# Graph attention: the masked logits and the weighted one-hots on ScalarE, the sums added in the accumulator

**Profiler page.** How to read it: one execution, slowest core, us unless ns; L and a number is a source line. 1 busy time by engine, 2 the same in 40 slices (tenths; PEclk the granted TensorE clock), 3 DMA queues, 4 the chain that set the end, 5 groups by cost and what they waited for, 6 DMA issues and landing times. The chain is left out here.

```text
span 8707.3 us, 149806 instructions
## 1 busy us (share of the span) xinstructions
PE 5796.7 (67%) x27481; PEld 4535.9 (52%) x27482; DVE 5510.9 (63%) x17380; ACT 1699.3 (20%) x7422; POOL 5982.3 (69%) x5787
## 2 busy tenths in 40 slices
PE   0499304444348889846667558888687887677876
PEld 0133103333214444435555457887577777577776
DVE  9999402222257777646666667777577777577776
ACT  0000000000011111112222113333233333233333
POOL 5888767777407777527777547777477777477774
PEclk9999755555567777778888767666667677577776
DMA  1000011111301111313333312222322223222223
GB/s 66 5 5 5 6 46 52 52 52 52 40 14 51 51 51 52 40 54 98 98 98 99 72 42 49 49 49 50 38 51 51 51 50 50 40 50 50 50 50 39
DMA packets 230748, 428.73 MB, mean 49 GB/s; under 512 B 99004, under 2 KB 136217, under 8 KB 229657
## 3 DMA queue, kind: packets, MB, share of 16 engines
q0 software_dynamic: 198080, 391.01, 19.5%
q1 hardware_dynamic: 32201, 31.52, 1.1%
q10 hardware_dynamic: 144, 3.41, 0.1%
HBM read 401.07 MB, written 24.49 MB: 49 GB/s over the span
## 5 line engine op out<-in xcount | busy, mean ns | idle before, releaser
L513 POOL DMA_INDIRECT gat_rows<-gat_table,gat_index x2496 | 2598.6, 1041 | 1074.8 <-issue 738.0
L513 POOL DMA_INDIRECT equivariant_rows<-equivariant_table,equivariant_index x832 | 812.7, 977 | 532.8 <-ACT equivariant_index L525 286.9
L513 POOL DMA_INDIRECT attention_rows<-attention_table,attention_index x832 | 856.7, 1030 | 436.5 <-issue 251.7
L351 POOL DMA_INDIRECT edges_by_receiver<-record,index x781 | 922.3, 1181 | 314.6 <-issue 237.7
L575 PE MATMUL gat_sums<-gat_rows,gat_weighted 128*125 128x129 f32 x4992 | 1060.7, 382 | 19.1 <-DVE gat_weighted L1837 11.3
L575 PE MATMUL gin_sums<-gin_rows,gin_onehot 128*125 128x128 f32 x1664 | 430.6, 439 | 933.7 <-DMA gin_rows<-in_x,gin_index 933.7
L1720 PE MATMUL gat_turned_bank<-ident,gat_other 128*125 128x128 f32 x2496 | 592.4, 375 | 666.9 <-DVE gat_other L1767 664.1
L575 PEld LDWEIGHTS gat_sums<-gat_rows,gat_weighted 128*125 128x125 f32 x4992 | 971.9, 287 | 71.2 <-DVE gat_weighted L1837 69.9
L513 POOL DMA_INDIRECT gin_rows<-in_x,gin_index x832 | 787.8, 947 | 275.5 <-issue 238.2
L575 PEld LDWEIGHTS gin_sums<-gin_rows,gin_onehot 128*125 128x125 f32 x1664 | 368.7, 326 | 995.6 <-DMA gin_rows<-in_x,gin_index 995.6
L1736 PEld LDWEIGHTS gat_terms_bank<-node_terms,gat_turned 125*128 125x128 f32 x4992 | 853.2, 257 | 0.0
(11 more groups left out here) (347 smaller groups left out, 10607.0 us busy)
## 6 DMA issues: line engine op xcount, KB each, us to landing
gat_rows<-gat_table,gat_index POOLq DMA_INDIRECT x2496, 2.6
gin_rows<-in_x,gin_index POOLq DMA_INDIRECT x832, 2.5
equivariant_rows<-equivariant_table,equivariant_index POOLq DMA_INDIRECT x832, 2.5
attention_rows<-attention_table,attention_index POOLq DMA_INDIRECT x832
edges_by_receiver<-record,index POOLq DMA_INDIRECT x782
records<-edges_by_receiver SPq DMA_DIRECT2D x1, 6656.0 KB, 18.5
gat_table<-h SPq DMA_DIRECT2D x6, 571.3 KB
edges_by_receiver<-records SPq DMA_DIRECT2D x1, 3328.0 KB, 18.9
```

Source lines behind the costliest of these rows:

```text
L351: pool.indirect_dma_start(out=table[:, :], out_offset=bass.IndirectOffsetOnAxis(ap=index[:, k % 2, c:c + 1], axis=0), in_=record[:, k % 2, ...
L513: pool.indirect_dma_start(out=rows[:, j, :], out_offset=None, in_=table, in_offset=bass.IndirectOffsetOnAxis(ap=index[:, j:j + 1], axis=0))\
```

**Old kernel.**

- median of three runs: 8705.71 us (8689.63 to 8713.2)
- profiled execution: 8708.63 us, span 8707.3 us
- TensorE matmul: 5796.7 us busy (67%)
- GpSimd: 5982.3 us busy (69%)
- VectorE: 5510.9 us busy (63%)
- ScalarE: 1699.3 us busy (20%)

**Task.**

```python
def _gat_conv(x, src, dst, ea, W, a_src, a_dst, We, a_edge, bias):
    n = x.shape[0]
    loops = jnp.arange(n, dtype=src.dtype)
    s = jnp.concatenate([src, loops])
    d = jnp.concatenate([dst, loops])
    ea_full = jnp.concatenate([ea, jnp.broadcast_to(ea.mean(0), (n, ea.shape[1]))], 0)
    h = x @ W
    al_s = h @ a_src
    al_d = h @ a_dst
    al_e = ea_full @ We @ a_edge
    alpha = jax.nn.leaky_relu(al_s[s] + al_d[d] + al_e, 0.2)
    amax = jax.ops.segment_max(alpha, d, num_segments=n)
    ex = jnp.exp(alpha - amax[d])
    denom = jax.ops.segment_sum(ex, d, num_segments=n)
    coef = ex / (denom[d] + 1e-16)
    return jax.ops.segment_sum(h[s] * coef[:, None], d, num_segments=n) + bias
```

**Change tried.** The masked logits and the weighted one-hots move from VectorE, one operation each for a group, to ScalarE, four activations each. They are computed from `other` as `FAR * other + source` and as `-weight * other + weight`; a new small activation makes `minus_weight`. The ring `run` goes: VectorE scales the accumulator's own block and adds to it, for which it reads the block's number into a register, and ScalarE's `store` copies only the running maxima. The lags of the stages change with it.

```diff
@@ scalar engine
+            def mask(k, s, used):
+                act.wait_ge(source_ready, made(k))
+                act.wait_ge(masked_turned, free(k, 2))
+                for j in range(GROUP):
+                    last = act.activation(masked[:, s % 2, j, :], other[:, s, j, :], ACT.Identity, scale=FAR,
+                                          bias=source[:, s % RING, j:j + 1])
+                last.then_inc(masked_ready, 1)
+
             def exponentials(k, s, used):
                 act.wait_ge(shift_ready, made(k))
+                act.wait_ge(weighted_ready, free(k, 2))
                 act.activation(weight[:, s % 2, :], weight[:, s % 2, :], ACT.Exp).then_inc(exp_ready, 1)
+                act.wait_ge(exp_ready, made(k))
+                act.nop(nofuse=True)
+                act.activation(minus_weight[:, s % 2, :], weight[:, s % 2, :], ACT.Copy, scale=-1.0)\
+                    .then_inc(negated, 1)
+
+            def weigh(k, s, used):
+                act.wait_ge(negated, made(k))
+                act.nop(nofuse=True)
+                act.wait_ge(summed, free(k, 2))
+                for j in range(GROUP):
+                    last = act.activation(weighted[:, s % 2, j, :], other[:, s, j, :], ACT.Identity,
+                                          scale=minus_weight[:, s % 2, j:j + 1], bias=weight[:, s % 2, j:j + 1])
+                last.then_inc(weighted_ready, 1)
 
             def store(k, s, used):
...
                     if p == 0:
-                        act.wait_ge(added, made(k))
+                        act.wait_ge(top_ready, made(k))
                         act.nop(nofuse=True)
                     act.wait_ge(*((stored, free(k, 1)) if p == 0 else (first_stored, made(k))))
                     act.nop(nofuse=True)
-                    act.copy(m.acc[:, ds(b, 1), 0:D + 1], run[:, s % RING, p, :])
                     act.copy(m.top[:, ds(b, 1)], m.node_terms[:, ds(k * GROUP_PAIRS + (p + 1), 1), 0])\
                         .then_inc(first_stored if p == 0 else stored, 1)
-                                   (3, turn_over), (8, store), (6, exponentials), (5, scales)], DEEP)
+                                   (4, mask), (7, weigh), (3, turn_over), (7, store), (5, scales), (6, exponentials)], DEEP)
@@ vector engine
-            def mask(k, s, used):
-                wait(source_ready, made(k))
-                wait(masked_turned, free(k, 2))
-                dve.scalar_tensor_tensor(masked[:, s % 2, :, :], other[:, s, :, :], FAR,
-                                         source[:, s % RING, :].unsqueeze(2).to_broadcast([SLOTS, GROUP, LANES]),
-                                         ALU.mult, ALU.add).then_inc(masked_ready, 1)
...
-            def weigh(k, s, used):
-                wait(exp_ready, made(k))
-                wait(summed, free(k, 2))
-                dve.scalar_tensor_tensor(weighted[:, s % 2, :, :], other[:, s, :, :], 0.0,
-                                         weight[:, s % 2, :].unsqueeze(2).to_broadcast([SLOTS, GROUP, LANES]),
-                                         ALU.is_equal, ALU.mult).then_inc(weighted_ready, 1)
+            def read(p):
+                def stage(k, s, used):
+                    block_of[p] = dve.value_load(m.receiver_block[0:1, ds(k * GROUP_PAIRS + p, 1)], min_val=0,
+                                                 max_val=BLOCKS - 1)
+                return stage
 
             def add_first(k, s, used):
...
-                wait(stored, free(k))
-                dve.scalar_tensor_tensor(run[:, s % RING, 0, :], run[:, (s - 1) % RING, GROUP_PAIRS - 1, :],
-                                         scale[:, s % RING, 0:1], sums_of_pair(s % 2, 0), ALU.mult, ALU.add)\
-                    .then_inc(first_added, 1)
+                run = m.acc[:, ds(block_of[0], 1), 0:D + 1]
+                dve.scalar_tensor_tensor(run, run, scale[:, s % RING, 0:1], sums_of_pair(s % 2, 0).unsqueeze(1), ALU.mult,
+                                         ALU.add).then_inc(first_added, 1)
...
-                (1, sources), (2, find), (0, match), (2, add_al_d), (3, edge_sums), (1, mask), (2, rectify_found),
-                (3, edge_alphas), (4, weigh), (2, run_top), (3, shifts), (5, add_first), (2, drops),
+                (1, sources), (2, find), (0, match), (2, add_al_d), (5, read(0)), (3, edge_sums), (5, read(1)),
+                (2, rectify_found), (3, edge_alphas), (2, run_top), (3, shifts), (5, add_first), (2, drops),
                 (5, add_second)], DEEP)
```

More of the change, by code:

```diff
@@ L1629, in gat_messages @@
          with_al_d, found_alpha, top_ready, first_drop, drop_ready, scale_ready, terms_spread, edge_sum, edge_alpha,
-         shift_ready, exp_ready, weighted_ready, summed, first_added, added, first_stored, stored,
+         shift_ready, exp_ready, negated, weighted_ready, summed, first_added, added, first_stored, stored,
          cleared) = (
@@ L1635, in gat_messages @@
                 "scale_ready", "terms_spread", "edge_sum", "edge_alpha", "shift_ready", "exp_ready",
-                "weighted_ready", "summed", "first_added", "added", "first_stored", "stored",
+                "negated", "weighted_ready", "summed", "first_added", "added", "first_stored", "stored",
                 "cleared"))
@@ L1646, in gat_messages @@
         alpha = ph.sbuf("alpha", [SLOTS, 2, GROUP])
-        weight = ph.sbuf("weight", [SLOTS, 2, GROUP])
+        weight, minus_weight = (ph.sbuf(n, [SLOTS, 2, GROUP]) for n in ("weight", "minus_weight"))
         top = ph.sbuf("top", [LANES, 2, GROUP_PAIRS])
@@ L1650, in gat_messages @@
         scale = ph.sbuf("scale", [LANES, RING, GROUP_PAIRS])
-        run = ph.sbuf("run", [LANES, RING, GROUP_PAIRS, D + 1])
         turned_bank = ph.psum("turned_bank", [128, GROUP, SLOTS])
@@ L1667, in _ @@
         def _(act):
-            for s in (index_ready, turned_ready, scale_ready, exp_ready, first_stored, stored):
+            for s in (index_ready, masked_ready, turned_ready, scale_ready, exp_ready, negated, weighted_ready,
+                      first_stored, stored):
                 act.sem_inc(s, CREDIT)
@@ L1696, in store @@
                     act.nop(nofuse=True)
-                    act.copy(m.acc[:, ds(b, 1), 0:D + 1], run[:, s % RING, p, :])
                     act.copy(m.top[:, ds(b, 1)], m.node_terms[:, ds(k * GROUP_PAIRS + (p + 1), 1), 0])\
                         .then_inc(first_stored if p == 0 else stored, 1)
-            act.wait_ge(cleared, 4)
+            act.wait_ge(cleared, 3)
             in_steps(act, GROUPS, [(0, index_stage(act, m, index, m.sender, gathered, index_ready)),
-                                   (3, turn_over), (8, store), (6, exponentials), (5, scales)], DEEP)
+                                   (4, mask), (7, weigh), (3, turn_over), (7, store), (5, scales), (6, exponentials)], DEEP)
         @block.gpsimd
@@ L1751, in _ @@
             dve.memset(m.acc[:, :, 0:D + 1], 0.0).then_inc(cleared, 1)
-            dve.memset(run[:, RING - 1, GROUP_PAIRS - 1, :], 0.0).then_inc(cleared, 1)
             dve.memset(m.node_terms[:, 0:1, :], FAR).then_inc(cleared, 1)
             dve.memset(m.top[:, :], FAR).then_inc(cleared, 1)
-            dve.wait_ge(cleared, 4)
-            for s in (other_ready, source_ready, masked_ready, found, with_al_d, found_alpha, top_ready, first_drop,
-                      drop_ready, edge_sum, edge_alpha, shift_ready, weighted_ready, first_added, added):
+            dve.wait_ge(cleared, 3)
+            for s in (other_ready, source_ready, found, with_al_d, found_alpha, top_ready, first_drop, drop_ready,
+                      edge_sum, edge_alpha, shift_ready, first_added, added):
                 dve.sem_inc(s, CREDIT)
@@ L1830, in shifts @@
                 wait(edge_alpha, made(k))
+                wait(weighted_ready, free(k, 2))
                 dve.tensor_tensor(weight[:, s % 2, :], alpha[:, s % 2, :], spread(s % 2)[:, :, 0], ALU.subtract)\
                     .then_inc(shift_ready, 1)
-            def weigh(k, s, used):
-                wait(exp_ready, made(k))
-                wait(summed, free(k, 2))
-                dve.scalar_tensor_tensor(weighted[:, s % 2, :, :], other[:, s, :, :], 0.0,
-                                         weight[:, s % 2, :].unsqueeze(2).to_broadcast([SLOTS, GROUP, LANES]),
-                                         ALU.is_equal, ALU.mult).then_inc(weighted_ready, 1)
+            block_of = {}
+            def read(p):
[3 more added lines that the diff above has]
+                return stage
             def add_first(k, s, used):
@@ L1845, in add_first @@
                 wait(scale_ready, made(k))
-                wait(stored, free(k))
-                dve.scalar_tensor_tensor(run[:, s % RING, 0, :], run[:, (s - 1) % RING, GROUP_PAIRS - 1, :],
-                                         scale[:, s % RING, 0:1], sums_of_pair(s % 2, 0), ALU.mult, ALU.add)\
-                    .then_inc(first_added, 1)
```

(12 more changed lines are left out.)

**Effect.** Change in run time: +0.88%.

The changed kernel takes 8775.4 us (median of 4, 8772.87 to 8793.06) beside 8703.4 us for the kernel before: a ratio of 1.0088, 95% interval 1.0069 to 1.0107. It is 72 us slower, where 8550 us was forecast.

A forecast was written before the change was run, and what follows sets the result against it. GpSimd's gathers were taken to bound the message stages at 5.36 us for each of 624 groups, ScalarE second. Of 0.36 us a group saved, 0.25 would arrive: 156 us, so 8550 us, range 8470 to 8700.

The forecast's parts named there:

- GpSimd sets the pace: In the three message stages, four gathers of 1.34 us make a group of 5.36 us, 624 groups; no other engine is that full.
- its gathers get shorter: Message stages: with mask and weigh off VectorE, a group's gathers cost about 5.0 us, saving 225 us if all goes.
- two operations of VectorE hold the gathers up: Message stages: gathers beginning before mask or weigh end just behind it; those beside the comparison keep 0.94 us.
- The gather of 1.41 us: Timeline before: it ends at 6615.96, 0.08 us after the 0.67 us mask operation, read as mask holding it up.
- 0.25 of 0.36 us a group arrive: Message stages: of 0.36 us a group saved on gathers, some 0.25 us reaches the kernel: 624 x 0.25 = 156 us.
- ScalarE needs 5.1 us a group: Eight activations 2.45 us, store halves 0.69 each, turn_over 0.6, index, scales, exponential, negation and wait 0.7: 5.1 us.
- the gathers' 5.0: GpSimd's group after the change, about 4 x 1.25 = 5.0 us, if all the holding up goes.
- stays below: VectorE gets two register loads, an estimated 0.4 us each, for 1.35 us removed, and does not become the limit.
- the second limit: ScalarE, at 5.1 us a group close behind the gathers' 5.0 us, in the message stages.
- The strongest way to the other side: Activations with scale and bias from memory, waits and loads bring ScalarE to 5.6 us a group: about 8850 us; slower 0.14.

**Why the prediction was wrong.**

**The main cause.** The change made the loops of VectorE and ScalarE longer (338 to 370 instructions, 223 to 295). Such a loop handles 8 groups between two backward branches, which is called a turn here. In two of the three convolutions, transfers of program text (8 KB packets of the instruction queue) came at each turn of a changed loop. VectorE's body began 4.0 us after its branch in the first convolution (its first operation 5.5 us after it) and 6.2 us in the second, ScalarE's 3.3 us in the first; without such transfers it takes 1.4 and 1.0 us. With idle instructions added ahead of the convolutions and nothing else changed, so that no loop was fetched again, the changed kernel took 8554.3 us in place of 8775.4, at a ratio of 0.9807 to the kernel before. The fetches cost it 221 us, three times the 72 us by which it is slower. The kernel before had such fetches too, five a turn in two convolutions, and they cost it nothing: with VectorE's loops moved, so that the stops behind its branch were 1.4, 1.4 and 6.4 us, it ran at a ratio of 1.0001.

The Trainium skill, "Runtime: NRT & Kernel Launch", section "Instruction fetch mechanics", says that a taken branch whose target is no longer in the engine's small instruction memory makes the engine wait for a transfer of the target. The traces agree: the first packet starts about 1 us after VectorE's branch, and the body begins 4.0 to 6.2 us after it.

**That GpSimd sets the pace and that its gathers get shorter: right.** The mean gather fell from 1041 to 974 ns, and the share of gathers over 1 us from 40% to 11%. Where the loops weren't fetched, a turn took 41.0 to 41.4 us in place of 43.3. In the third convolution of the changed kernel 32 gathers of 0.976 us and 0.30 us between them are 40.8 us.

**That two operations of VectorE hold the gathers up (mask and weigh, 500 elements each) and that the comparison which builds `other` doesn't: wrong, it is three.** In the kernel before none of the 1444 gathers that began while none of the three ran took over 0.97 us, not even the 591 during which one of the three began. Those that began while one ran took in the mean 1.23 us (mask, 167 gathers), 1.17 us (weigh, 436) and 1.16 us (comparison, 449). The gather of 1.41 us that the prediction read beside the mask began at 6614.55, within the comparison and before the mask; first that comparison in the timeline of before (start us, duration us), then such a pair in the timeline of after:

```profile
6614.48 0.67 DVE L1767 TENSOR_TENSOR gat_other<-ramp,records 128x500 f32<-128x500 f32 x1
...
7922.62 0.67 DVE L1788 TENSOR_TENSOR gat_other<-ramp,records 128x500 f32<-128x500 f32 x1
...
7922.69 1.41 POOL L513 DMA_INDIRECT gat_rows<-gat_table,gat_index  x1 [0.30 <-issue]
```

**That 0.25 of 0.36 us a group arrive, 156 us: the size came by luck, and only without the fetches.** With the loops placed, 8718.0 - 8554.3 = 164 us arrived. The forecast took off almost a third of the gain because ScalarE would hold the rest back. The traces show something else: above 0.945 us a gather, the gathers that began beside mask and weigh cost 145 us in the kernel before, and those beside the comparison 96 us. The comparison stayed on VectorE, and in the placed kernel it costs 98 us. GpSimd's gathers took 145 us less there and its idle time ahead of them 4 us less. The forecast number of 8550 us describes that kernel, not the one that was built.

**That ScalarE needs 5.1 us a group, near the gathers' 5.0: too much for a group, and it left out the turn.** ScalarE's least step from one group to the next is 4.29 us. Start us, duration us in the timeline of ScalarE after:

```profile
6611.35 1.26 ACT L1687 ACTIVATE gat_masked<-gat_other,gat_source 128x125 f32<-128x125 f32 x4
6612.52 1.62 ACT L1706 ACTIVATE gat_weighted<-gat_other,gat_weight,gat_minus_weight 128x125 f32<-128x125 f32 x4
6614.05 0.57 ACT L1674 ACTIVATE gat_turned<-gat_turned_bank 125x512 f32<-125x512 f32 x1
6614.53 0.18 ACT L1720 COPY top<-node_terms  x1
6614.90 0.19 ACT L1720 COPY top<-node_terms  x1 [0.19 <-ACT top L1720]
6615.26 0.20 ACT L1680 ACTIVATE gat_scale<-gat_drop 125x2 f32<-125x2 f32 x1 [0.17 <-DVE gat_drop L1827]
```

The eight activations, put at 2.45 us, take 2.7 (from 6611.35 to 6614.05). The two halves of the store, put at 0.69 us each, take 0.37 without the large copies. Cutting the eight to 32 of 125 columns took 0.6 us from the least step and brought the kernel only from 8775.4 to 8732.4 us.

**That VectorE "stays below", with loads of 0.4 us for 1.35 us removed: wrong in size.** Its least step between two groups was 3.70 us before and is 4.43 us after, though two operations of 0.67 us left it. The timeline of VectorE after:

```profile
6705.79 0.15 DVE L1806 TENSOR_TENSOR gat_top<-gat_top,node_terms 125x2 f32<-125x2 f32 x1
6706.36 0.16 DVE L1834 TENSOR_TENSOR gat_alpha<-gat_source,gat_terms_bank 128x4 f32<-128x4 f32 x1 [0.42 <-issue]
6707.19 0.16 DVE L1812 SCALAR_TENSOR_TENSOR gat_top<-gat_top 125x2 f32<-125x2 f32 x1 [0.67 <-issue]
```

The idle 0.42 and 0.67 us are the two register loads: each holds the engine's instructions for about 0.7 us, from its first instruction to the end of its range check. Taken out, the least step is 3.21 us, so the two loads cost 1.2 us and not 0.8, and the rest of the change took 0.5 us off the step and not 1.35. So 57% busy was no sign of room. 8 x 3.70 + 4.5 = 34.1 us had 9 us to spare in a turn of 43.3; 8 x 4.43 + 6.2 = 41.6 us has none in one of 41.0.

**The step that failed** is the one from the cost of a group to the cost of the convolution. I compared what each engine does for a group and put the stop once in 8 groups at nothing, though the trace of before showed it in full: 36.0 us in nine waits of "issue" at the first operation of the loop in 400 us. It cost nothing there; after the change the part of the stops that the fetches make cost 221 us. I took ScalarE's busy time for the second limit. That it was instead the loss of the time in which a stop could be made up is argued from the steps above, not shown by a run. The strongest way to the other side that I named (ScalarE at 5.6 us a group, 8850 us) is not what happened: its least step is 4.29 us.

**What stays open.** Why a stop is passed on nearly in full. Counted from the branch to the engine's first operation, the stops of the two engines grew together by 6.1 us a turn in the first convolution and by 4.8 in the second against the third, and the turns by 6.7 and 4.0 us. Neither engine's own work explains the first: 8 x 4.43 + 5.5 = 40.9 us on VectorE and 8 x 4.29 + 3.6 = 37.9 on ScalarE are far below the turn of 47.7 us. Lightening ScalarE alone left turns of 46.2 and 44.5 us, taking VectorE's loads out alone left 45.8 and 43.6 us. In the code, ScalarE's mask of a group waits for VectorE's `sources` of it, and VectorE's `find` waits, through TensorE, for that mask, over rings of two: each can run about one group ahead of the other. That this is the cause was argued, not shown; a pipeline with more groups between the two wasn't tried.

**What to carry to other kernels.**

Where a hardware loop paces several engines, compare for a whole turn, not for one group: the steps of each engine plus the stop behind its backward branch, and ask whether the engine that waits for it has that much to spare. A stop that is free today can be what a rebalancing makes you pay for, as here, so look for waits of "issue" at a body's first operation and for the count of instruction packets. When a change alters the length of a loop, time it at more than one place of the loop before judging it; here the same operations gave ratios of 1.009, 0.990 and 0.981 by their place alone. And read an engine's room from the least distance between two of its steps: register loads and address arithmetic are not in its busy time. When you look for what holds an instruction up, sort all its occurrences by what was running as each began; one row in which two operations lie beside it can name the wrong one.

**What the runs showed of the hardware that I had not expected.**

- A loop of 338 or 370 instructions on VectorE, or of 295 or 327 on ScalarE, is fetched in five packets of 8 KB each turn or not at all, by where it begins. Within a fetched loop the fetches lie 128 instructions apart (139 and 267 of 370). All of these observations fit a limit of three blocks of 128 instructions for these two engines, but that is a fit and not shown: the beginning was counted from the program and checked against the moments of the fetches, good to some ten instructions only, and two of my placements missed. TensorE doesn't follow it: its loop, some 450 records a turn, was never seen fetched again, as there are turns with no packet at all.
- The stop behind the branch depends on the place too: 4.0 us, 6.2 us and 6.4 us to VectorE's body with the same five packets. Without fetches 1.4 us remain on VectorE and 1.0 us on ScalarE after the change, spent on the loop's registers.
- A gather on GpSimd takes 0.94 us when nothing disturbs it and up to 1.47 us when it begins while VectorE runs a 128x500 fp32 operation with two inputs in SBUF, be it scalar_tensor_tensor or tensor_tensor. A gather that had begun before the operation kept its length (591 such gathers in the kernel before, the longest 0.96 us), and so did one that began beside the maximum search, a tensor_reduce of 0.69 us that reads PSUM (166, the longest 0.96 us). The Trainium skill, "SBUF — State Buffer", section "Who interferes with whom", tells of a port pair that VectorE and GpSimd share, and says that an operation with two SBUF inputs contends only with GpSimd's reads. Which port it is here, no run shows.
